# Dense sweep of a four-layer graph network: first normalization on ScalarE with ReLU, first residual on VectorE, attention rows added by an accumulating DMA, new orders in the slots

**Profile.** How to read it: one execution, slowest core, us unless ns; L and a number is a source line. 1 busy time by engine, 2 the same in 40 slices (tenths; PEclk the granted TensorE clock), 3 DMA queues, 4 the chain that set the end, 5 groups by cost and what they waited for, 6 DMA issues and landing times.

```text
span 2982.8 us, 40858 instructions
## 1 busy us (share of the span) xinstructions
PE 2330.2 (78%) x10930; PEld 1504.5 (50%) x10930; DVE 2152.7 (72%) x8542; ACT 1403.6 (47%) x3992; POOL 1247.4 (42%) x1013
## 2 busy tenths in 40 slices
PE   3888865545786774556468874999999999999998
PEld 1444432323444443545434442666666666666665
DVE  7888864425665653444357663999999999999997
ACT  3565621102443442222144441666666666666665
POOL 6774026657877886778668874000000000000000
PEclk9888888877998987777789887999999999999999
DMA  6565335556998425764323334444444344444441
GB/s 184 178 194 158 111 90 117 96 75 106 144 150 130 72 53 135 175 158 80 41 46 54 52 51 103 145 132 144 141 138 145 132 145 137 141 142 137 145 134 40
DMA packets 396496, 354.13 MB, mean 119 GB/s; under 512 B 33062, under 2 KB 308249, under 8 KB 396313
## 3 DMA queue, kind: packets, MB, share of 16 engines
q1 hardware_dynamic: 319513, 286.43, 34.0%
q0 software_dynamic: 76800, 65.80, 14.4%
HBM read 195.77 MB, written 156.35 MB: 118 GB/s over the span
## 4 chain that ended last, share of the span: by engine, by line
PE 41%; POOL 22%; issue 13%; DVE 10%; DMA 9%; ACT 5%; SPq 0%; DVEq 0%; POOLq 0%; ACTq 0%
PE pb L1041 6%; POOL sum_weighted L555 4%; POOL sum_mean L555 4%; PE pb L1000 4%; DMA sum_attention<-area,idxO 3%; POOL sum_attention L555 3%; PE pb L1010 3%; POOL rows_val L525 3%; PE pb L1024 3%; PE pb L811 3%; PE pb L1052 3%; POOL sum_edge_mlp L555 3%; PE pb L1050 3%; POOL rows_dst L525 3%; PE pb L1012 3%
## 5 line engine op out<-in xcount | busy, mean ns | idle before, releaser
L779 ACT ACTIVATE rows_dst<-rows_src,rows_val 128x128 f32<-128x128 f32 x784 | 311.6, 482 | 6.0 <-DVE rows_val L1471 5.9
L603 ACT ACTIVATE area<-pb 128x512 f32<-128x512 f32 (+1 forms) x175 | 88.2, 533 | 403.8 <-DMA sum_attention<-area,idxO 213.9
L1407 DVE BATCH_NORM_STATS2 rows_val<-rows_src 128x6 f32<-128x128 f32 x1176 | 246.2, 278 | 15.2 <-issue 11.8
L1041 PE MATMUL pb<-w,rows_dst 128*128 128x256 f32 x784 | 221.7, 405 | 0.0
L555 POOL DMA_INDIRECT sum_attention<-area,idxO x100 | 158.5, 1585 | 119.9 <-DMA sum_attention<-area,idxO 77.9
L1000 PE MATMUL pb<-ident,rows_dst 128*128 128x128 f32 x1176 | 177.9, 274 | 36.0 <-DVE rows_dst L1476 31.9
L600 ACT ACTIVATE rows_dst<-pb 128x512 f32<-128x512 f32 x196 | 115.1, 587 | 171.0 <-PE pb L1000 171.0
L814 PE MATMUL pb<-bias_parts,ones 3*128 3x512 bf16 x246 | 97.8, 398 | 123.7 <-ACT hTA L600 114.6
L555 POOL DMA_INDIRECT sum_mean<-area,idxO x100 | 160.2, 1602 | 56.0 <-issue 27.7
L606 ACT ACTIVATE sd<-mv,eps 128x4 f32<-128x4 f32 (+1 forms) x125 | 37.1, 297 | 311.2 <-DVE mv L1078 311.1
L555 POOL DMA_INDIRECT sum_edge_mlp<-area,idxO x100 | 164.3, 1643 | 42.9 <-issue 28.6
(11 more groups left out here) (240 smaller groups left out, 6480.6 us busy)
## 6 DMA issues: line engine op xcount, KB each, us to landing
sum_weighted<-zeros SPq DMA_DIRECT2D x18, 1430.0 KB
rows_src<-sum_weighted SPq DMA_DIRECT2D x98, 260.0 KB, 4.2
sum_attention<-bo_b SPq DMA_DIRECT2D x18, 1408.0 KB
sum_edge_mlp<-zeros SPq DMA_DIRECT2D x18, 1408.0 KB, 7.4
sum_mean<-zeros SPq DMA_DIRECT2D x18, 1408.0 KB, 7.6
rows_dst<-in_x SPq DMA_DIRECT2D x98, 256.0 KB, 2.6
rows_val<-sum_edge_mlp SPq DMA_DIRECT2D x98, 256.0 KB, 3.6
rows_src<-sum_mean SPq DMA_DIRECT2D x98, 256.0 KB, 4.2
```

Source lines behind the costliest of these rows:

```text
L779: ins = act.activation(o[:, u, :], i[:, u, :], func, scale=m[:, 2, t:t + 1], bias=m[:, 3, t:t + 1])
L1041: last = pe.matmul(pb[:, 5 + k, 2 * C * u:2 * C * (u + 1)], B("u2", n)[:, 2 * k + u, :], w2[:, :], start=False, stop=True, skip_group_chec ...
L1407: ins = v.bn_stats(st16[g][:, tile0 + u, :], tiles[:, u, 0:C])
```

**Starting point.**

| what | value |
|---|---|
| time, median of 3 executions | 3000.63 us (2997.26 to 3002.98) |
| the profiled execution: its own time, and the span of its profile | 2984.57 us, 2982.8 us |
| busy over the whole span: TensorE, VectorE, ScalarE, GpSimd | 78%, 72%, 47%, 42% |
| busy in 2400 to 2800 us: TensorE, VectorE, ScalarE, GpSimd | 398.16, 379.79, 269.04, 0.00 us |
| granted TensorE clock, mean of the span and in 2400 to 2800 us | 0.897 and 1.00 |
| load of a 256 KB block of x in the sweep, issue to landing | 2.6 us (S1: 3.5 us) |
| indirect DMA that adds 128 x 128 values, time of it on GpSimd | 1.6 us |
| share of the DMA engines' time in 2000 to 2900 us | 4 tenths in each slice, 140 GB/s |

**Computes.**

```
x1 = x + S0                                    # layer 0
h1 = relu(layernorm(x1))
x2 = x1 + h1 + relu(h1 @ Wn1a + S1 + bn1) @ Wn2 + bn2      # layer 1 (its own residual is h1)
h2 = relu(layernorm(x2));  c = h2 + S2 / (denominator, norm)
x3 = x2 + beta + layernorm(relu(c @ W1 + b1) @ W2 + b2) * gamma     # layer 2
h4 = relu(layernorm(x3))
out = x3 + h4 @ Wout_a + S3 / count + b_out    # layer 3
```

**Patch.** The first normalization (scale and shift, four tiles) goes from VectorE to ScalarE, which applies ReLU in the same instruction; the copy of the transposed block out of PSUM then needs no ReLU. The residual h1 of layer 1 was added on TensorE by four matmuls of the transposed h1 against the identity; it is now one VectorE addition over the group into x1. The addition x + S0, one VectorE instruction over the group, is gone: x is loaded straight into the buffer x1, and GpSimd issues a DMA that adds the rows of S0 into it. Loads of S1 and S2 wait for their own buffers. The orders of the steps in a slot change on TensorE, ScalarE and VectorE: the combination of layer 2 and its transposes move to the next slot (lag LB + 1), the squares of S2 come one slot earlier, and the third residual moves behind the output.

```diff
-        D_COUNTS = dict(s2=8, x1=8, s3=8, xn1=2, xn4=2, h2=2, hT1=2, hT2=2, hT4=2, u1=2, u2=2,
-                        o=4, x=4, s0=4, s1=4, squares=1)
+        D_COUNTS = dict(s2=8, x1=8, s3=8, h1=2, xn4=2, h2=2, hT1=2, hT2=2, hT4=2, u1=2, u2=2,
+                        o=4, s1=4, squares=1)
...
@@ -470,8 +475,17 @@
                 return bases[n.number] if isinstance(n.number, int) else n.number * ROWS
 
             def fetch(n):
-                for name, t in (("x", x), ("s0", S0), ("s1", S1), ("s2", S2)):
-                    sp.dma_start(B(name, n), rows_of(t, base_of(n))).then_inc(d_in[n.residue % 4], 16)
+                if n.from_number(8):
+                    hold(dd["o4"], n.number - 7)
+                if n.from_number(4):
+                    hold(d_sum[n.residue % 4], n.quarter * 16)
+                sp.dma_start(B("x1", n), rows_of(x, base_of(n))).then_inc(d_x[n.residue % 4], 16)
+                if n.from_number(4):
+                    hold(dd["hid1"], n.number - 3)
+                sp.dma_start(B("s1", n), rows_of(S1, base_of(n))).then_inc(d_in[n.residue % 4], 16)
+                if n.from_number(8):
+                    hold(dd["comb"], n.number - 7)
+                sp.dma_start(B("s2", n), rows_of(S2, base_of(n))).then_inc(d_in[n.residue % 4], 16)
...
             def sp_slot(g, now):
                 if (n := g(0)) is not None:
-                    if n.from_number(4):
-                        hold(dd["x1a"], n.number - 3)
-                        hold(dd["hid1"], n.number - 3)
-                    if n.from_number(8):
-                        hold(dd["comb"], n.number - 7)
                     fetch(n)
                 if (n := g(LD - 2)) is not None:
                     if n.from_number(8):
...
                 hold(*ph.due("scat", 64 * G))
+
+            def rows_at_base(n):
+                return bases[n.number] if isinstance(n.number, int) else n.number * ROWS
+
+            def pool_slot(g, now):
+                if (n := g(0)) is not None:
+                    hold(d_x[n.residue % 4], nth(n))
+                    pool.dma_start(B("x1", n), rows_of(S0, rows_at_base(n)), accum_op=ALU.add)\
+                        .then_inc(d_sum[n.residue % 4], 16)
+
+            slots(pool, pool_slot, NG - 1, 2)
 
         @block.scalar
...
@@ -764,38 +793,30 @@
                     ins.then_inc(dd["sq"], 1)
                     act.wait_ge(dd["sq"], n.number + 1)
                     act.activation(nr4[n.residue % 2][:, :], sq4[n.residue % 2][:, :], ACT.Sqrt).then_inc(dd["norm"], 1)
-                par = now.residue % 2
-                m = mv16[par]
                 act.wait_ge(dd["var"], now.number + 1)
                 root(sd16[par][:, :], m[:, 1, :]).then_inc(dd["sd"], 1)
-
+                if (n := g(LB + 1)) is not None:
+                    act.wait_ge(dd["cT"], n.number + 1)
+                    cp(B("hT2", n), bank(3)).then_inc(dd["cTs"], 1)
+                if (n := g(1)) is not None:
+                    act.wait_ge(dd["hid1"], n.number + 1)
+                    relu(B("u1", n), bank(1), bn1c[:, 0:1]).then_inc(dd["u1"], 1)
+                act.wait_ge(dd["rs"], now.number + 1)
+                if (n := g(0)) is not None:
+                    norm(B("h1", n), B("x1", n), 0, ACT.Relu).then_inc(dd["h1"], 1)
                 if (n := g(LB + 1)) is not None:
                     act.wait_ge(dd["hid2"], n.number + 1)
                     relu(B("u2", n), bank(4), b1c[:, 0:1]).then_inc(dd["u2"], 1)
-
-                def norm(o, i, tile0, func):
-                    for u in range(U):
-                        t = tile0 + u
-                        ins = act.activation(o[:, u, :], i[:, u, :], func, scale=m[:, 2, t:t + 1], bias=m[:, 3, t:t + 1])
-                    return ins
-
-                act.wait_ge(dd["rs"], now.number + 1)
+                if (n := g(LD)) is not None:
+                    norm(B("xn4", n), B("x1", n), 3 * U, ACT.Identity).then_inc(dd["xn4"], 1)
                 if (n := g(LB)) is not None:
                     norm(B("h2", n), B("x1", n), U, ACT.Relu).then_inc(dd["h2"], 1)
-                if (n := g(LD)) is not None:
-                    norm(B("xn4", n), B("x1", n), 3 * U, ACT.Identity).then_inc(dd["xn4"], 1)
                 if (n := g(0)) is not None:
                     act.wait_ge(dd["t1"], n.number + 1)
-                    relu(B("hT1", n), bank(0)).then_inc(dd["h1"], 1)
+                    cp(B("hT1", n), bank(0)).then_inc(dd["hT1"], 1)
                 if (n := g(LD)) is not None:
                     act.wait_ge(dd["t4"], n.number + 1)
                     relu(B("hT4", n), bank(3)).then_inc(dd["h4"], 1)
-                if (n := g(0)) is not None:
-                    act.wait_ge(dd["hid1"], n.number + 1)
-                    relu(B("u1", n), bank(1), bn1c[:, 0:1]).then_inc(dd["u1"], 1)
-                if (n := g(LB)) is not None:
-                    act.wait_ge(dd["cT"], n.number + 1)
-                    cp(B("hT2", n), bank(3)).then_inc(dd["cTs"], 1)
 
             slots(act, act_slot, NG - 1 + LF)
 
@@ -1002,6 +1023,11 @@
 
             def pe_slot(g, now):
 
+                if (n := g(LB + 1)) is not None:
+                    pe.wait_ge(dd["comb"], n.number + 1)
+                    if (nd := g(LD + 1)) is not None:
+                        pe.wait_ge(dd["h4"], nd.number + 1)
+                    tr(3, B("h2", n)).then_inc(dd["cT"], 1)
                 if (n := g(LD + 1)) is not None:
                     pe.wait_ge(dd["h4"], n.number + 1)
                     if n.from_number(1):
@@ -1019,44 +1045,26 @@
                     pe.wait_ge(dd["u1"], n.number + 1)
                     if n.from_number(1):
                         pe.wait_ge(dd["x2"], n.number)
-                    bias_rows(2, b_n2)
-                    for u in range(U):
-                        pe.matmul(bank(2)[:, u, :], B("hT1", n)[:, u, :], ident[:, :], start=False, stop=False,
-                                  skip_group_check=True)
-                        last = pe.matmul(bank(2)[:, u, :], B("u1", n)[:, u, :], wn2[:, :], start=False, stop=True,
-                                         skip_group_check=True)
-                    last.then_inc(dd["m1"], 1)
+                    per_tile(2, B("u1", n), wn2[:, :], b_n2).then_inc(dd["m1"], 1)
                 if (n := g(0)) is not None:
-                    pe.wait_ge(dd["xn1"], n.number + 1)
-                    tr(0, B("xn1", n)).then_inc(dd["t1"], 1)
+                    pe.wait_ge(dd["h1"], n.number + 1)
+                    tr(0, B("h1", n)).then_inc(dd["t1"], 1)
                 if (n := g(LB + 1)) is not None:
                     pe.wait_ge(dd["u2"], n.number + 1)
                     if n.from_number(1):
                         pe.wait_ge(dd["x3"], n.number)
-                    for k in range(2):
-                        pe.matmul(pb[:, 5 + k, :], ones16[0:3, :],
-                                  parts3[:, b_2:b_2 + 2 * C].unsqueeze(1).broadcast_to([3, 2, 2 * C]),
-                                  start=True, stop=False, skip_group_check=True)
-                        for u in range(2):
-                            last = pe.matmul(pb[:, 5 + k, 2 * C * u:2 * C * (u + 1)], B("u2", n)[:, 2 * k + u, :], w2[:, :],
-                                             start=False, stop=True, skip_group_check=True)
-                    last.then_inc(dd["h2p"], 1)
+                    both_products(5, B("u2", n)).then_inc(dd["h2p"], 1)
                 if (n := g(LD)) is not None:
                     pe.wait_ge(dd["xn4"], n.number + 1)
                     tr(3, B("xn4", n)).then_inc(dd["t4"], 1)
                 if (n := g(0)) is not None:
-                    pe.wait_ge(dd["h1"], n.number + 1)
+                    pe.wait_ge(dd["hT1"], n.number + 1)
                     pe.wait_ge(d_in[n.residue % 4], loads_due(n))
                     pe.matmul(pb[:, 1, :], wn1[:, 0, :], B("hT1", n), start=True, stop=False, skip_group_check=True)
                     for u in range(U):
                         last = pe.matmul(bank(1)[:, u, :], B("s1", n)[:, u, :], ident[:, :], start=False,
                                          stop=True, skip_group_check=True)
                     last.then_inc(dd["hid1"], 1)
-                if (n := g(LB)) is not None:
-                    pe.wait_ge(dd["comb"], n.number + 1)
-                    if (nd := g(LD)) is not None:
-                        pe.wait_ge(dd["h4"], nd.number + 1)
-                    tr(3, B("h2", n)).then_inc(dd["cT"], 1)
 
             slots(pe, pe_slot, NG + LD)
 
...
 
             def bn(g, tile0, tiles):
                 for u in range(U):
                     ins = v.bn_stats(st16[g][:, tile0 + u, :], tiles[:, u, 0:C])
                 return ins
-
-            def attend(n):
-                v.wait_ge(d_in[n.residue % 4], loads_due(n))
-                tt(B("x1", n), B("x", n), B("s0", n), ALU.add).then_inc(dd["x1a"], 1)
 
             def dve_slot(g, now):
```

(153 more changed lines are left out.)

**Estimate beforehand.** The prediction took TensorE to bound the sweep: 10.3 us of work plus 0.2 us of waits gave 10.5 us a slot instead of 11.24, saving 0.74 x 98 = 73 us, so 3000.6 - 73 = 2928 us, range 2900 to 2972 us.

**Outcome.** Faster: a run takes 1.5% less time than it did.

| | before | after |
|---|---|---|
| time, median | 2998.95 us (2994.07 to 3002.98, 4 runs) | 2953.7 us (2951.54 to 2958.82, 4 runs) |
| ratio after / before | | 0.9852, 95% interval 0.9832 to 0.9872 |
| profiled execution: its own time, span | 2984.57 us, 2982.8 us | 2953.78 us, 2952.1 us |
| start of the last addition of edge sums to the end of the span | 1834.7 to 2982.8: 1148.1 us | 1846.4 to 2952.1: 1105.7 us |

The kernel became 1.5% faster, 45 us of the medians. The dense sweep of the two profiles differs by 42.4 us (last row). The phases ahead of the sweep are the same code; in these two executions they ended 12 us apart, which is why the two spans differ by only 31 us.

What follows compares the result with a forecast made beforehand.

Steps and rivals of the forecast that it cites:

- TensorE bounds the sweep and the slot shrinks from 11.24 to about 10.5 us: Dense sweep: TensorE, busy 398.16 of 400 us, sets the slot, which falls from 11.24 to 10.5 us.
- The 0.89 us of matmuls: Each sweep slot: removing four 128x128 identity matmuls takes 0.89 us off TensorE, from 11.19 to 10.3 us.
- The forecast of 0.2 us of waiting for the combination: Each slot's start: TensorE's transposes of the combination wait for VectorE, an estimated 0.2 us beyond busy time.
- VectorE at 9.56 us and ScalarE at 9.5 us a slot stay under TensorE: Each slot: VectorE falls from 10.67 to 9.56 us, ScalarE rises from 7.56 to 9.5 us, TensorE has 10.3 us.
- VectorE's relief of 1.11 us: Each slot: VectorE loses the first normalization, 1.11 us; the residual replaces the S0 addition at the same size, 0.68 us.
- The sum, (11.24 - 10.5) x 98 = 73 us: Whole sweep: 0.74 us saved in each of 98 slots, 73 us in all, taking 3000.6 to 2928 us.
- The adding DMA counted as nothing: S0 rows added by DMA: over one slot of slack behind its load, data loaded before anyway, so no cost counted.
- The forecast's way to a slower kernel: Late adding DMA or its traffic holds every slot: 11.8 us a slot, 3055 us; slower by over 0.2% had chance 0.09.

**Why the prediction was right in direction and mechanism, and 28 us too high in the saving.**

**Main cause of the outcome.** The change made the kernel 45 us faster (ratio 0.9852) because four matmuls against the identity, 0.89 us of TensorE in each slot of the dense sweep, were replaced by a VectorE addition, in an order of steps that keeps TensorE as the limit. With those matmuls alone put back the kernel took 3008.0 us, ratio 1.0023 (1.0005 to 1.0042), against 0.9852 with them gone, and the slot went from 10.53 to 11.30 us.

**TensorE bounds the sweep and the slot shrinks from 11.24 to about 10.5 us.** Right: 10.53 us, all of it TensorE in the chain. The 0.89 us of matmuls are real: with them put back the second product of layer 1 takes 1.98 us in the chain, where the changed kernel takes 1.09 us. The forecast of 0.2 us of waiting for the combination is the 0.18 us seen at its transposes; 11.24 - 0.89 + 0.18 is the measured 10.53 us.

**VectorE at 9.56 us and ScalarE at 9.5 us a slot stay under TensorE.** Right on the changed kernel, where VectorE waits 1.2 us a slot; with its loop written out they are busy 356.01 and 345.78 of 400 us, which is 9.4 and 9.1 us a slot. The prediction listed VectorE's relief of 1.11 us beside TensorE's; it isn't needed. With the normalization back on VectorE the kernel took 2949.2 us (ratio 0.984) at the same slot of 10.53 us; with the sum of S0 back on VectorE 2958.4 us (0.9859), again 10.53 us. Each of the two moves alone only fills or empties idle time. Whether both could go back at once was not tried; 1.03 and 0.6 us are together more than the 1.2 us that VectorE has free, so one of them may be needed.

**The orders.** The prediction followed the new order to find its waits, but gave the orders no value of their own, though they decide the sign. With all three moves of work in the orders of before the kernel took 3131.0 us (ratio 1.0438): VectorE stood behind 3.2 us of ScalarE in each slot of 11.96 us. With the orders of before and the normalization left on VectorE it took 3008.9 us (1.0044). There the undisturbed slot was 10.97 us, set by VectorE, and the turns of the loop, with dips of TensorE's clock at eight of nine, used up more than was won. Against these two the new orders gave 3131.0 to 2953.7 us with all three moves, and 3008.9 to 2949.2 us with the normalization on VectorE. The orders were changed together; that it is the combination, postponed to the next slot, that lets TensorE's saving through is argued from the chain of waits and was not tried by itself.

**The sum, (11.24 - 10.5) x 98 = 73 us.** This is the step that missed, with 45 us measured. It treated all slots as undisturbed ones and counted neither the loop nor the two ends. In the traces:

| part of the sweep | before | after | gain |
|---|---|---|---|
| last addition of edge sums to first second residual | 23.5 us | 27.1 us | -3.6 us |
| first to last second residual, 97 distances | 1090.0 us | 1036.8 us | 53.1 us |
| last second residual to the end | 34.7 us | 41.8 us | -7.1 us |
| sum | 1148.1 us | 1105.7 us | 42.4 us |

The undisturbed difference over 97 distances would be 0.71 x 97 = 69 us. Most of the gap to 53 us is the loop over eight slots. At each jump back VectorE starts 1.2 to 1.9 us late (9 times, 14.3 us in all). A turn costs 1.9 to 2.4 us more than eight undisturbed slots, 3.8 to 4.2 us where the clock fell as well, and 0.7 us before. With the loop written out the changed kernel took 2933.3 us instead of 2953.7, and all long slots were gone: its 97 distances are 1011.5 us, 25 us fewer than with the loop. How much the kernel before would gain from that was not run; by 0.7 us a turn and some nine turns it would be an estimated 6 us. The Trainium skill, "Runtime: NRT & Kernel Launch", section "Instruction fetch mechanics", says that a taken branch whose target is outside the current window must fetch the target page before execution goes on; the 1.4 us of "issue" (idle with nothing to wait for) that the chain shows just behind one of the jumps agree with that, though no run here shows that VectorE waits for a fetch there.

The turn became dearer because TensorE's shorter slot no longer hides VectorE's delay. In the same orders with the matmuls put back (11.30 us a slot, and 0.6 us less for VectorE) eight of the nine turns cost 0.1 to 0.4 us; at 10.53 us TensorE idles 1.4 to 2.1 us at each turn behind the late combination. How busy VectorE is doesn't tell the price by itself: with the normalization back on VectorE (389 of 400 us busy) it starts only 0.7 to 0.8 us late at the jump, and a turn costs 1.6 us. In three turns of the changed kernel the clock fell as well, which is most of the difference between 2 and 4 us. Stretches of the profile after at one of them:

```profile
2184.00:2188.00 4.00, 3.83 (x21) 2.59 (x19) 3.23 (x15) 3.17 (x14) 0.72 (x1) 1.00 0.85 214
2188.00:2192.00 4.00, 2.25 (x7) 1.13 (x8) 3.46 (x19) 1.75 (x5) 0.00 (x0) 0.90 0.02 3
```

The chain there goes on with slower matmuls:

```profile
2189.75 0.65 PE pb L1021 x4
2190.40 0.32 PE pb L835
2190.72 1.51 PE pb L1036 x2
2192.23 1.71 PE pb L1038 x8
```

The two last take 1.06 and 0.89 us in an undisturbed slot, so the dip costs 1.3 us. The Trainium skill, "TensorE: Matmul & The Clock Gate", section "What's actually happening", says that a gate passes the full clock to a busy TensorE and half of it to an idle one; the trace agrees in that the fall follows TensorE's idle time at the turn, though six of the nine turns had such idle time and no fall. The kernel without the loop has no dip there (from 2400 to 2800 us granted clock 1.00, TensorE busy 400.00 of 400 us).

The two ends: at the start x must land before the S0 rows can be added to it, and the first statistics waited 10.8 us for the adding DMA (before, both loads ran together). The start takes 25.6 to 28.9 us in the six kernels with the adding DMA, and 23.5 and 22.1 us in the two without it (the kernel before, and the changed kernel with the sum back on VectorE). The end goes with the orders: 41.8 to 47.3 us in the five kernels with the new ones, 34.7 to 36.0 us in the three with those of before. Which of the moved steps makes the 7.1 us was not tested.

**The adding DMA counted as nothing.** Right but for the start: it lands 5.0 us after issue, GpSimd spends 0.86 us on it, and after the first group the statistics never waited for it. The forecast's way to a slower kernel, statistics that wait for it in each slot or VectorE slowed by its traffic, did not come about: a VectorE instruction of the combination takes 343 ns after and 347 ns before.

**What to carry to other kernels.**

When one engine is busy nearly all the time, price a change by the work that it takes off that engine, then look in the order of the slot for who would become the limit: here the same three moves of work gave 1.5% in one order and cost 4.4% in the other, and two of them gave 1.6% in one and cost 0.4% in the other. Moves that only fill or empty idle time of other engines may be left out, as each of two here could. Before multiplying a slot's saving by the number of slots, read the unusual slots too (the turn of the loop, the start, the drain). Their cost changes with the slot: here a turn of the loop cost 0.7 us before, mostly 2.2 us after, and writing out the loop was worth another 20 us.

**What the hardware showed beyond expectation.**

- A jump back of the loop left VectorE without work for 1.2 to 1.9 us in the changed kernel and cost it about 2.2 us a turn, more than the pause itself (3.8 to 4.2 us with a dip of the clock); straight-line slots ran at 10.52 to 10.54 us with no exception among some ninety.
- Gaps of 1.6, 1.9 and 2.1 us in TensorE's work at the turns were followed by a dip of its clock, and six others of 1.4 to 1.9 us were not; with the normalization back on VectorE the nine gaps were 0.8 to 0.9 us and no dip followed. In the kernel with the orders of before and the normalization on VectorE, TensorE busy 374 of 400 us, the mean granted clock was 0.97, and that kernel was 0.4% slower than the kernel before, which has 0.89 us more of matmuls in each slot, 2 us of gaps in 400 and a clock of 1.00.
